# Value products in pairs and a ring of four probability tiles in a fused transformer kernel's first attention

## The chip, the cores and the metric

The kernel runs on one core of a Trainium2 chip. The metric is the device time of one launch in microseconds, as the median of several runs. A profile is one execution taken by the hardware profiler; its span runs from the first to the last instruction, and the time of the same execution is a little longer.

## The reference

Four transformer layers with modulated norms work on x of shape 4 x 1024 x 128 in float32; each layer is an attention followed by a feed-forward part. The change is in the first attention alone:

```python
Q = (X @ Wq).reshape(n, s, 16, 64)          # n = 4 batches, s = 1024 tokens
K = (X @ Wk).reshape(n, s, 16, 64)
V = (X @ Wv).reshape(n, s, 16, 64)
attn = softmax(einsum('bshe,bthe->bsth', Q, K / sqrt(64)), axis=2)
A = einsum('bsth,bthe->bshe', attn, V).reshape(n, s, 1024)
return X + gelu(A) @ Wpost
```

It has 16 heads of width 64 and no causal mask, so that every query meets all 1024 keys.

## The kernel before

`program` runs eight sublayers one after the other. The first, `attention0` (line 2121 on), begins with a norm and a transpose, and then runs one block in which every engine has its own program. The program loops over 4 batches and, inside, over 8 pairs of heads: 32 bodies in all. A body works on one head pair and has two halves, c = 0 and c = 1, one for each 512 queries. Ahead of the loop stand the projections and the first half's eight scores of the first pair, so that each body finds the scores of its first half done.

What TensorE does in a body, by the names that the lists of the order use:

- At its start the value projection of the pair (line 2283), eight small products into the two banks `blk_ps`, which VectorE and ScalarE copy to `vst` (lines 2414 and 2342).
- `("B", kt)`, `blocks`, line 2265: eight 128x128 transposes of the probabilities of key tile kt, four for each head. The first four go to bank `blk_ps[0]`, which VectorE copies to `blk` (line 2422), the other four to `blk_ps[1]`, which ScalarE copies (line 2350). Each set of four waits for the copy of its bank's tile before (`s_ed`, `s_ea`).
- `("W", kt)`, `weigh`, line 2252: two products in the code, four matmul records in the profile, of the values of tile kt with the transposed probabilities in `blk`, summed over the eight key tiles in bank `at_ps`. It waits for both copies of its tile.
- `("S", n)`, `score`, line 2239: four matmuls, scores of 128 queries against all keys, to `score_ps[n % 2]`, two buffers of two banks. VectorE takes the maximum (`maximum`, line 2382), then ScalarE the exponential with its sum (`exponentiate`, line 2325). Score n waits until the exponential of score n - 2 is done (`s_P`). The first half makes the scores of the second half; the second half makes those of the next body's first half.
- `("P", n)`, `project`, line 2227: one of the four projections of the next head pair (queries and keys, for each of two heads), through the same two buffers. ScalarE takes the high part (`split_high`, line 2320), VectorE the low part (`split_low`, lines 2374 and 2377).
- At each half's end the product with `diag` (line 2300) that spreads the inverse sums over the rows; GpSimd made `diag` (line 2212) after VectorE's reciprocal (`invert_sums`, line 2389), which stands behind the copy of tile 0. VectorE then normalises (`normalise`, lines 2394 and 2396).

The order is written out by hand in two lists, `first` and `second` (lines 2174 to 2182), which TensorE, VectorE and ScalarE all unroll; VectorE and ScalarE skip the entries W. Before, the two halves are:

```
first:  B0 S0  B1 S1 W0  B2 S2 W1  B3 S3 W2  B4 S4 W3  B5 S5 W4  B6 S6 W5  B7 S7 W6 W7
second: B0 P0  B1 P1 W0  B2 P2 W1  B3 P3 W2  B4 S0 W3 S1  B5 S2 W4 S3  B6 S4 W5 S5  B7 S6 W6 S7 W7
```

`blk` holds two key tiles of both heads; tile kt lies at `2 * (kt % 2)`. `s_pv` counts the products of W, two a tile. It starts at 4 (line 2402), so that the copy of tile kt waits for W of tile kt - 2, and the copies of `vst` wait until all W of the body before are done. SyncE's queue loads the weights of the next pair: `wqk` once the four projections are made, `wv` behind the value projection.

Of the kernel before, what the change touches and what calls it, by code (L numbers as in the profile page):

```python
# [17 lines left out]
ACT = mybir.ActivationFunctionType  # L18
AX = mybir.AxisListType.X

P = 128
BATCH = 4
SEQ = 1024
TILES = SEQ // P
# [3 lines left out]
CH = 512  # L28
# [2093 lines left out]
def attention0(nc, t, sem, d):  # L2122
# [13 lines left out]
    NS, NB = 8, 16  # L2136
# [9 lines left out]
    s_ed, s_ea = sem("a0_blocks_by_vector"), sem("a0_blocks_by_scalar")  # L2146
    s_pv = sem("a0_values_weighted")
# [6 lines left out]
    with ExitStack() as ctx:  # L2154
        def sb(n, s, dt=F32):
            return ctx.enter_context(nc.sbuf_tensor(f"a0_{n}", s, dt))
# [6 lines left out]
        nmax, sums, rec = sb("nmax", [P, 2 * NS]), sb("sums", [P, 2, NS]), sb("rec", [P, 2, NS])  # L2163
        diag = sb("diag", [P, NS, P])
        spread = sb("spread", [P, CH])
        blk = sb("blk", [P, 4, CH])
        at = sb("at", [P, PAIRS, SEQ])
        score_ps = [t.PS[:, 2 * k:2 * k + 2, :].rearrange("p b f -> p (b f)") for k in range(2)]
        blk_ps = [t.PS[:, 4 + k, :] for k in range(2)]
# [3 lines left out]

        first, second = [], []
        for kt in range(TILES):
            weighed = [("W", kt - 1)] if kt else []
            first += [("B", kt), ("S", kt)] + weighed
            second += [("B", kt)] + ([("P", kt)] + weighed if kt < 4 else
                                     [("S", 2 * kt - 8)] + weighed + [("S", 2 * kt - 7)])
        first.append(("W", TILES - 1))  # L2180
        second.append(("W", TILES - 1))
        orders = [first, second]

        def load(sp):
# [5 lines left out]
        with nc.Block() as block:  # L2190
# [25 lines left out]
            def _(pe):  # L2216
# [26 lines left out]
                def weigh(it, c, kt):  # L2243
                    U = 2 * it + c
                    if kt == 0:
                        pe.wait_ge(s_at, U + 1)
                        pe.wait_ge(s_vd, it + 1)
                        pe.wait_ge(s_va, it + 1)
                    pe.wait_ge(s_ed, U * TILES + kt + 2)
                    pe.wait_ge(s_ea, U * TILES + kt + 2)  # L2250
                    for j in range(2):
                        pe.matmul(at_ps[WIDE * j:WIDE * (j + 1), :], vst[:, kt, WIDE * j:WIDE * (j + 1)],  # L2252
                                  blk[:, 2 * (kt % 2) + j, :], start=(kt == 0), stop=(kt == TILES - 1),
                                  skip_group_check=True).then_inc(s_pv, 1)

                def blocks(it, c, kt):
# [17 lines left out]
                with pe.Fori(0, BATCH) as b:  # L2274
                    with pe.Fori(0, PAIRS) as p:
                        it = b * PAIRS + p
# [9 lines left out]
                        for c in range(2):  # L2286
# [12 lines left out]
                            for j in range(2):  # L2299
                                mm = pe.matmul(rec_ps[WIDE * j:WIDE * (j + 1), :], ones[:],  # L2300
                                               diag[:, 4 * j:4 * j + 4, :].rearrange("p i f -> p (i f)"),
                                               start=True, stop=True, skip_group_check=True)
# [3 lines left out]
                    for k in range(PAIRS):  # L2306
                        pe.wait_ge(s_ge, b * PAIRS + k + 1)
                        for c in range(2):
                            mm = pe.matmul(t.PS[:, 6 + c, :], wo[:, k, :], at[:, k, c * CH:(c + 1) * CH],
                                           start=(k == 0), stop=(k == PAIRS - 1))  # L2310
# [3 lines left out]
            @block.scalar  # L2314
            def _(act):
                def split_high(J, k):
                    h, r = k // 2, k % 2
                    act.wait_ge(s_pj, J * 4 + k + 1)
                    dst = (qs, kh)[r][:, h, :]
                    act.activation(dst, score_ps[r], ACT.Copy, scale=scale if r == 0 else 1.0).then_inc(s_hi, 1)  # L2320

                def exponentiate(J, c, n):
                    j, i = n // 4, n % 4
                    act.wait_ge(s_mx, J * 2 * NS + NS * c + n + 1)
                    act.activation(probs[c][:, j, i, :], score_ps[n % 2], ACT.Exp,  # L2325
                                   bias=nmax[:, NS * c + n:NS * c + n + 1],
                                   accum_out=sums[:, c, n:n + 1]).then_inc(s_P, 1)

                act.sem_inc(s_P, 2)
                act.sem_inc(s_ea, 1)  # L2330
                for k in range(4):
                    split_high(0, k)
                for n in range(NS):
                    exponentiate(0, 0, n)
                with act.Fori(0, BATCH) as b:
                    act.wait_ge(s_vp, b * PAIRS * 2 + 1)
                    act.activation(hb[:], t.HT[:, bass.ds(b * SEQ, SEQ)], ACT.Copy).then_inc(s_hb, 1)
                    with act.Fori(0, PAIRS) as p:
                        it = b * PAIRS + p
                        act.wait_ge(s_vp, it * 2 + 3)  # L2340
                        act.wait_ge(s_pv, it * 2 * NB + 4)
                        act.activation(vst[:, 4:8, :].rearrange("p i f -> p (i f)"), blk_ps[1], ACT.Copy).then_inc(s_va, 1)
                        for c in range(2):
                            U = 2 * it + c
                            for what, n in orders[c]:
                                if what == "B":
                                    m = U * NB + 2 * n + 1
                                    act.wait_ge(s_T, m + 1 + 2 * NB)
                                    act.wait_ge(s_pv, m + 1)
                                    act.activation(blk[:, 2 * (n % 2) + 1, :], blk_ps[1], ACT.Copy).then_inc(s_ea, 1)  # L2350
                                elif what == "P":
                                    split_high(it + 1, n)
                                elif what == "S" and c == 0:
                                    if n == 0:
                                        act.wait_ge(s_T, it * 2 * NB + 2 * NB)
                                        act.wait_ge(s_rc, it * 2 + 1)
                                    exponentiate(it, 1, n)
                                elif what == "S":
                                    if n == 0:
                                        act.wait_ge(s_T, it * 2 * NB + 3 * NB)  # L2360
                                        act.wait_ge(s_rc, it * 2 + 2)
                                    exponentiate(it + 1, 0, n)
                    act.wait_ge(s_at, (b + 1) * PAIRS * 2 + 1)
                    for k in range(PAIRS):
                        act.activation(at[:, k, :], at[:, k, :], ACT.Gelu).then_inc(s_ge, 1)

            @block.vector
            def _(dve):
# [30 lines left out]
                dve.sem_inc(s_vp, 1)  # L2399
                dve.sem_inc(s_T, 2 * NB)  # L2400
                dve.sem_inc(s_ed, 1)
                dve.sem_inc(s_pv, 4)
                dve.sem_inc(s_rc, 1)
                dve.sem_inc(s_at, 1)
                for k in range(4):
# [3 lines left out]
                with dve.Fori(0, BATCH) as b:  # L2409
                    with dve.Fori(0, PAIRS) as p:  # L2410
                        it = b * PAIRS + p
                        dve.wait_ge(s_vp, it * 2 + 2)
                        dve.wait_ge(s_pv, it * 2 * NB + 4)
                        dve.tensor_copy(vst[:, 0:4, :].rearrange("p i f -> p (i f)"), blk_ps[0]).then_inc(s_vd, 1)
                        for c in range(2):
                            U = 2 * it + c
                            for what, n in orders[c]:
                                if what == "B":
                                    m = U * NB + 2 * n
                                    dve.wait_ge(s_T, m + 1 + 2 * NB)  # L2420
                                    dve.wait_ge(s_pv, m + 1)
                                    dve.tensor_copy(blk[:, 2 * (n % 2), :], blk_ps[0]).then_inc(s_ed, 1)  # L2422
                                    if n == 0:
                                        if c == 1:
                                            normalise(it, p, 0)
                                        invert_sums(it, c)
                                elif what == "P":
                                    split_low(it + 1, n)
                                elif what == "S" and c == 0:
                                    maximum(it, 1, n)  # L2430
                                elif what == "S":
                                    maximum(it + 1, 0, n)
                        normalise(it, p, 1)

                    dve.wait_ge(s_y, b + 1)
                    for c in range(2):
                        y = t.YT[:, bass.ds(b * SEQ + c * CH, CH)]
                        dve.tensor_tensor(y, t.PS[:, 6 + c, :], t.HT[:, bass.ds(b * SEQ + c * CH, CH)],
                                          ALU.add).then_inc(s_z, 1)
                    for c in range(2):  # L2440
                        dve.wait_ge(s_z, b * 2 + c + 1)
                        y = t.YT[:, bass.ds(b * SEQ + c * CH, CH)]
                        dve.tensor_scalar(y, y, t.MOD[:, 0, GATE_A, bass.ds(b, 1)], None, ALU.mult).then_inc(s_yt, 1)
# [156 lines left out]
```

## Time and profile before

| | us |
|---|---|
| median of three runs | 5098.07 |
| lowest and highest run | 5085.99, 5104.14 |
| the profiled execution, its time | 5113.55 |
| the profiled execution, its span | 5111.8 |

The profiled execution has 67,589 instructions. The first attention's loop fills the part of the span from about 76 to 2030 us; behind it come the seven other sublayers. A row of the timeline gives the start of a group of like instructions, its length from its first start to its last end, the engine, the line of the kernel, what it writes and reads, how many instructions it holds, and in brackets the idle time of the engine before it with what ended it. TensorE's matmuls are pipelined and their ends are modelled, so the groups overlap a little; starts are measured. In the names, `a_` stands for the attention's tiles.

### The profile page before, as it was taken

How to read it: one execution, taken by the hardware profiler on the slowest of the kernel's cores; microseconds unless marked ns; L12 is line 12 of the kernel's file. 1: busy time of each engine (PE TensorE's matmuls, PEld its weight loads, DVE VectorE, ACT ScalarE, POOL GpSimd, SP SyncE). 2: the span in 40 equal slices, each digit the busy share in tenths (PEclk: the TensorE clock that was granted, in tenths of full speed). 3: DMA queues.
4: the chain of work that ended last, by engine and by line, in shares of the span. 5: the costliest groups of instructions: out<-in, count | busy, mean ns of one | idle time of the engine just before them, and what ended most of it. 6: DMA issues, size and time to landing. Idle time of an engine off the chain costs nothing. (4 is left out here: it accounts for less than half of the span.)

```text
span 5111.8 us, 67589 instructions
## 1 busy us (share of the span) xinstructions
PE 4230.1 (83%) x21763; PEld 2228.2 (44%) x21763; DVE 3134.4 (61%) x6680; ACT 2383.1 (47%) x4327; POOL 784.3 (15%) x795
## 2 busy tenths in 40 slices
PE   6999999999999998794788896975788875995146
PEld 4555555555555554442333333332333334442035
DVE  5666566656666665444777666754676767227943
ACT  4555555555555554342455563522566551442012
POOL 0000000000000000232111212311222110330222
PEclk9999999999999999797788897986888887997558
DMA  1000000000000000000011100001110100000022
GB/s 41 5 6 5 5 5 5 7 3 7 5 5 5 6 5 11 9 8 30 35 50 45 44 19 14 8 15 43 44 43 28 46 20 1 11 7 4 0 85 75
DMA packets 68975, 103.30 MB, mean 20 GB/s; under 512 B 12736, under 2 KB 52288, under 8 KB 63808
## 3 DMA queue, kind: packets, MB, share of 16 engines
q1 hardware_dynamic: 66752, 96.92, 5.7%
q0 software_dynamic: 2048, 4.20, 0.3%
q8 instruction: 92, 1.51, 0.1%
q14 instruction: 83, 0.68, 0.0%
HBM read 75.01 MB, written 27.00 MB: 20 GB/s over the span
## 5 line engine op out<-in xcount | busy, mean ns | idle before, releaser
L1987 ACT ACTIVATE a_p<-PS 128x512 f32<-128x512 f32 (+3 forms) x1536 | 670.8, 491 | 475.7 <-PE PS L1878 467.5
L2325 ACT ACTIVATE a_p<-PS,a_nmax 128x1024 f32<-128x1024 f32 x520 | 580.0, 1115 | 478.9 <-DVE a_nmax L2382 465.4
L2382 DVE TENSOR_REDUCE a_nmax<-PS 128x1 f32<-128x1024 f32 x520 | 636.9, 1225 | 252.8 <-PE PS L2239 250.1
L2062 DVE TENSOR_REDUCE a_nmax<-PS 128x2 f32<-128x1024 f32 (+3 forms) x640 | 571.9, 902 | 324.9 <-PE PS L1888 319.1
L2265 PEld LDWEIGHTS PS<-ident,a_p 128*128 128x128 f32 x4096 | 451.5, 141 | 312.4 <-issue 241.3
L2265 PE MATMUL PS<-ident,a_p 128*128 128x128 f32 x4096 | 550.6, 277 | 12.5 <-issue 11.8
L2252 PE MATMUL PS<-a_blk,a_vst 128*64 128x512 f32 x2048 | 545.3, 616 | 0.0
L1878 PE MATMUL PS<-a_qs,a_ks 64*128 64x512 f32 (+3 forms) x1536 | 437.9, 484 | 121.7 <-DMA a_qs<-a_nmaxt 80.7
L2422 DVE COPY a_blk<-PS 128x512 f32<-128x512 f32 x512 | 352.0, 687 | 188.6 <-PE PS L2265 186.6
L1888 PE MATMUL PS<-a_ks,a_qs 64*128 64x512 f32 (+3 forms) x1536 | 357.8, 415 | 110.9 <-DMA a_qs<-a_qs 86.8
L1915 PE MATMUL PS<-a_p,a_vst 128*32 128x256 f32 (+2 forms) x4608 | 417.8, 438 | 13.9 <-ACT a_at L1995 12.2
L1878 PEld LDWEIGHTS PS<-a_qs,a_ks 64*128 64x128 f32 x1536 | 193.2, 205 | 484.0 <-ACT a_p L1987 300.6
L2212 POOL TENSOR_TENSOR a_diag<-ident,a_rec 128x1024 f32<-128x1024 f32 x64 | 121.5, 1898 | 1814.0 <-DVE a_rec L2389 1814.0
L2350 ACT ACTIVATE a_blk<-PS 128x512 f32<-128x512 f32 x512 | 302.8, 591 | 175.7 <-PE PS L2265 175.7
L2239 PE MATMUL PS<-a_kh,a_qs 128*128 128x512 f32 x1040 | 371.3, 438 | 5.2 <-ACT a_p L2325 4.1
L2239 PE MATMUL PS<-a_kl,a_qs 128*128 128x512 f32 x1040 | 325.6, 394 | 0.0
L2066 DVE CUSTOM_DVE_ANT_0 PS<-PS,a_mask 128x128 f32<-128x128 f32 x1024 | 275.5, 311 | 40.0 <-PE PS L1888 39.4
L1852 POOL TENSOR_SCALAR_AFFINE_SELECT a_p<-a_p 128x512 f32<-128x512 f32 x256 | 163.2, 637 | 854.6 <-ACT a_p L1987 854.5
L2227 PE MATMUL PS<-HT,a_wqk 128*128 (+1 forms) x528 | 249.9, 596 | 2.1 <-POOL a_ones L2207 1.4
L1888 PEld LDWEIGHTS PS<-a_ks,a_qs 64*128 64x128 f32 x1536 | 187.5, 218 | 139.8 <-DMA a_qs<-a_qs 87.3
L429 PE MATMUL PS<-f_h,f_w 128*128 128x512 f32 x512 | 240.8, 594 | 2.6 <-DVE f_h L477 2.4
L2239 PEld LDWEIGHTS PS<-a_kl,a_qs 128*128 128x128 f32 x1040 | 195.2, 188 | 44.9
(356 smaller groups left out, 5756.3 us busy)
## 6 DMA issues: line engine op xcount, KB each, us to landing
a_qs<-a_split SPq DMA_DIRECT2D x128, 128.0 KB
a_ks<-a_split SPq DMA_DIRECT2D x64, 256.0 KB
a_wqk<-in_L_qk SPq DMA_DIRECT2D x33, 256.0 KB, 2.6
a_split<-a_high SPq DMA_DIRECT2D x16, 512.0 KB
a_split<-a_low SPq DMA_DIRECT2D x16, 512.0 KB
f_w<-in_L_w SPq DMA_DIRECT2D x32, 128.0 KB, 2.1
a_qs<-a_nmaxt SPq DMA_DIRECT2D x256, 4.0 KB
f_sel_f<-in_gate_rows SPq DMA_DIRECT2D x3, 1024.0 KB, 4.8
```

Of the source, the lines that this page charges most:

```text
L1878: pe.matmul(tp[:, 0:WIDTH[s]], ks[r:r + ROWS, it % STACKS, p, kt * P:(kt + 1) * P], qs[r:r + ROWS, it % STACKS, p, (c + 1) * CH - WIDTH[s] ...
L1888: mm = pe.matmul(ps[:, h, 0:WIDTH[s]], qs[r:r + ROWS, new % STACKS, p, i * P:(i + 1) * P], ks[r:r + ROWS, new % STACKS, p, k0:k0 + WIDTH[s ...
L1915: mm = pe.matmul(at_ps[32 * j:32 * j + 32, CH - WIDTH[s] + q0:CH - WIDTH[s] + q1], vst[:, b % 2, kt, (g * J + j) * K9:(g * J + j) * K9 + 3 ...
L1987: act.activation(probs[:, x % RING, j, 0:WIDTH[s]], filled(("T", it, s, j))[:, 0:WIDTH[s]], ACT.Exp, scale=scale).then_inc(s_tf, 1)
L2062: last = dve.tensor_reduce(nm[:, it % 2, place, 2 * p:2 * p + 2, i % 4], ps[:, :, 0:rest], AX, ALU.max, negate=True)
L2239: mm = pe.matmul(score_ps[n % 2][:, g * CH:(g + 1) * CH], q, part[:, j, g * CH:(g + 1) * CH], start=(part is kh), stop=(part is kl))
L2252: pe.matmul(at_ps[WIDE * j:WIDE * (j + 1), :], vst[:, kt, WIDE * j:WIDE * (j + 1)], blk[:, 2 * (kt % 2) + j, :], start=(kt == 0), stop=(kt ...
L2265: mm = pe.transpose(blk_ps[j][:, i * P:(i + 1) * P], probs[c][:, j, i, kt * P:(kt + 1) * P], t.ident[:])
L2325: act.activation(probs[c][:, j, i, :], score_ps[n % 2], ACT.Exp, bias=nmax[:, NS * c + n:NS * c + n + 1], accum_out=sums[:, c, n:n + 1]).t ...
L2350: act.activation(blk[:, 2 * (n % 2) + 1, :], blk_ps[1], ACT.Copy).then_inc(s_ea, 1)
L2382: dve.tensor_reduce(nmax[:, NS * c + n:NS * c + n + 1], score_ps[n % 2], AX, ALU.max, negate=True).then_inc(s_mx, 1)
L2422: dve.tensor_copy(blk[:, 2 * (n % 2), :], blk_ps[0]).then_inc(s_ed, 1)
```

## The change

W is no longer issued behind each tile from the second on. Behind tiles 2, 4 and 6 the products of the two tiles before are made in one go, and those of tiles 6 and 7 at the half's end. In `second`, from tile 4 on, they stand between the two scores, as W did before:

```
first:  B0 S0  B1 S1  B2 S2 W0 W1  B3 S3  B4 S4 W2 W3  B5 S5  B6 S6 W4 W5  B7 S7 W6 W7
second: B0 P0  B1 P1  B2 P2 W0 W1  B3 P3  B4 S0 W2 W3 S1  B5 S2 S3  B6 S4 W4 W5 S5  B7 S6 S7 W6 W7
```

`blk` grows from two key tiles to four (from 4 x 512 to 8 x 512 floats a partition), tile kt lies at `2 * (kt % 4)`, and the counter `s_pv` starts at 8, so that the copy of tile kt waits for W of tile kt - 4. The number of instructions stays the same.

```diff
--- before.py
+++ after.py
@@ -2163,7 +2163,7 @@
         nmax, sums, rec = sb("nmax", [P, 2 * NS]), sb("sums", [P, 2, NS]), sb("rec", [P, 2, NS])
         diag = sb("diag", [P, NS, P])
         spread = sb("spread", [P, CH])
-        blk = sb("blk", [P, 4, CH])
+        blk = sb("blk", [P, 8, CH])
         at = sb("at", [P, PAIRS, SEQ])
         score_ps = [t.PS[:, 2 * k:2 * k + 2, :].rearrange("p b f -> p (b f)") for k in range(2)]
         blk_ps = [t.PS[:, 4 + k, :] for k in range(2)]
@@ -2173,12 +2173,12 @@
 
         first, second = [], []
         for kt in range(TILES):
-            weighed = [("W", kt - 1)] if kt else []
+            weighed = [("W", kt - 2), ("W", kt - 1)] if kt and kt % 2 == 0 else []
             first += [("B", kt), ("S", kt)] + weighed
             second += [("B", kt)] + ([("P", kt)] + weighed if kt < 4 else
                                      [("S", 2 * kt - 8)] + weighed + [("S", 2 * kt - 7)])
-        first.append(("W", TILES - 1))
-        second.append(("W", TILES - 1))
+        first += [("W", TILES - 2), ("W", TILES - 1)]
+        second += [("W", TILES - 2), ("W", TILES - 1)]
         orders = [first, second]
 
         def load(sp):
@@ -2250,7 +2250,7 @@
                     pe.wait_ge(s_ea, U * TILES + kt + 2)
                     for j in range(2):
                         pe.matmul(at_ps[WIDE * j:WIDE * (j + 1), :], vst[:, kt, WIDE * j:WIDE * (j + 1)],
-                                  blk[:, 2 * (kt % 2) + j, :], start=(kt == 0), stop=(kt == TILES - 1),
+                                  blk[:, 2 * (kt % 4) + j, :], start=(kt == 0), stop=(kt == TILES - 1),
                                   skip_group_check=True).then_inc(s_pv, 1)
 
                 def blocks(it, c, kt):
@@ -2338,7 +2338,7 @@
                     with act.Fori(0, PAIRS) as p:
                         it = b * PAIRS + p
                         act.wait_ge(s_vp, it * 2 + 3)
-                        act.wait_ge(s_pv, it * 2 * NB + 4)
+                        act.wait_ge(s_pv, it * 2 * NB + 8)
                         act.activation(vst[:, 4:8, :].rearrange("p i f -> p (i f)"), blk_ps[1], ACT.Copy).then_inc(s_va, 1)
                         for c in range(2):
                             U = 2 * it + c
@@ -2347,7 +2347,7 @@
                                     m = U * NB + 2 * n + 1
                                     act.wait_ge(s_T, m + 1 + 2 * NB)
                                     act.wait_ge(s_pv, m + 1)
-                                    act.activation(blk[:, 2 * (n % 2) + 1, :], blk_ps[1], ACT.Copy).then_inc(s_ea, 1)
+                                    act.activation(blk[:, 2 * (n % 4) + 1, :], blk_ps[1], ACT.Copy).then_inc(s_ea, 1)
                                 elif what == "P":
                                     split_high(it + 1, n)
                                 elif what == "S" and c == 0:
@@ -2399,7 +2399,7 @@
                 dve.sem_inc(s_vp, 1)
                 dve.sem_inc(s_T, 2 * NB)
                 dve.sem_inc(s_ed, 1)
-                dve.sem_inc(s_pv, 4)
+                dve.sem_inc(s_pv, 8)
                 dve.sem_inc(s_rc, 1)
                 dve.sem_inc(s_at, 1)
                 for k in range(4):
@@ -2410,7 +2410,7 @@
                     with dve.Fori(0, PAIRS) as p:
                         it = b * PAIRS + p
                         dve.wait_ge(s_vp, it * 2 + 2)
-                        dve.wait_ge(s_pv, it * 2 * NB + 4)
+                        dve.wait_ge(s_pv, it * 2 * NB + 8)
                         dve.tensor_copy(vst[:, 0:4, :].rearrange("p i f -> p (i f)"), blk_ps[0]).then_inc(s_vd, 1)
                         for c in range(2):
                             U = 2 * it + c
@@ -2419,7 +2419,7 @@
                                     m = U * NB + 2 * n
                                     dve.wait_ge(s_T, m + 1 + 2 * NB)
                                     dve.wait_ge(s_pv, m + 1)
-                                    dve.tensor_copy(blk[:, 2 * (n % 2), :], blk_ps[0]).then_inc(s_ed, 1)
+                                    dve.tensor_copy(blk[:, 2 * (n % 4), :], blk_ps[0]).then_inc(s_ed, 1)
                                     if n == 0:
                                         if c == 1:
                                             normalise(it, p, 0)
```

## Rows read from the trace of the kernel before

**Rows 1.** The page's table of engines: busy us (share of the span) xinstructions

```profile
PE 4230.1 (83%) x21763; PEld 2228.2 (44%) x21763; DVE 3134.4 (61%) x6680; ACT 2383.1 (47%) x4327; POOL 784.3 (15%) x795
```

**Rows 2.** One body: window, length, PE, PEld, DVE, ACT, POOL busy (x), PEclk, DMA

```profile
798.51:856.81 58.30, 57.88 (x299) 32.82 (x297) 38.48 (x43) 32.35 (x54) 3.80 (x2) 1.00 0.02 6
```

**Rows 3.** Timeline, TensorE, first half: start, length (us), line, out<-in, xcount, [idle before <-releaser]

```profile
801.80 0.71 PE L2239 MATMUL PS<-a_kh,a_qs 128*128 128x512 f32 x2
...
802.82 1.04 PE L2265 MATMUL PS<-ident,a_p 128*128 128x128 f32 x8
803.61 0.70 PE L2239 MATMUL PS<-a_kh,a_qs 128*128 128x512 f32 x2
...
804.71 1.08 PE L2252 MATMUL PS<-a_blk,a_vst 128*64 128x512 f32 x4
805.72 1.10 PE L2265 MATMUL PS<-ident,a_p 128*128 128x128 f32 x8
806.57 0.71 PE L2239 MATMUL PS<-a_kh,a_qs 128*128 128x512 f32 x2
...
807.68 1.08 PE L2252 MATMUL PS<-a_blk,a_vst 128*64 128x512 f32 x4
```

**Rows 4.** Timeline, TensorE, end of the first half

```profile
822.49 1.94 PE L2252 MATMUL PS<-a_blk,a_vst 128*64 128x512 f32 x8
```

**Rows 5.** Timeline, TensorE, second half, by the projections

```profile
826.15 1.88 PE L2227 MATMUL PS<-HT,a_wqk 128*128 x4
827.87 1.04 PE L2265 MATMUL PS<-ident,a_p 128*128 128x128 f32 x8
828.74 1.88 PE L2227 MATMUL PS<-HT,a_wqk 128*128 x4
830.55 1.08 PE L2252 MATMUL PS<-a_blk,a_vst 128*64 128x512 f32 x4
831.56 1.09 PE L2265 MATMUL PS<-ident,a_p 128*128 128x128 f32 x8
```

**Rows 6.** Timeline, TensorE, second half, by the scores

```profile
842.02 0.73 PE L2239 MATMUL PS<-a_kh,a_qs 128*128 128x512 f32 x2
...
843.06 1.03 PE L2265 MATMUL PS<-ident,a_p 128*128 128x128 f32 x8
843.85 0.71 PE L2239 MATMUL PS<-a_kh,a_qs 128*128 128x512 f32 x2
...
844.95 1.08 PE L2252 MATMUL PS<-a_blk,a_vst 128*64 128x512 f32 x4
845.96 0.73 PE L2239 MATMUL PS<-a_kh,a_qs 128*128 128x512 f32 x2
```

**Rows 7.** Timeline, VectorE and ScalarE, first half

```profile
804.16 0.68 DVE L2422 COPY a_blk<-PS 128x512 f32<-128x512 f32 x1
804.28 1.11 ACT L2325 ACTIVATE a_p<-PS,a_nmax 128x1024 f32<-128x1024 f32 x1 [1.52 <-DVE a_nmax L2382]
...
805.38 0.59 ACT L2350 ACTIVATE a_blk<-PS 128x512 f32<-128x512 f32 x1
```

**Rows 8.** Timeline, VectorE, second half

```profile
829.12 1.23 DVE L2374 SCALAR_TENSOR_TENSOR a_qs<-PS,a_qs 64x1024 fp32r<-64x1024 f32 x1 [0.89 <-ACT a_qs L2320]
...
830.38 0.69 DVE L2422 COPY a_blk<-PS 128x512 f32<-128x512 f32 x1
```

**Rows 9.** Timeline, the eight scores ahead of the loop

```profile
60.72 0.73 PE L2239 MATMUL PS<-a_kh,a_qs 128*128 128x512 f32 x2 [1.17 <-ACT a_p L2325]
...
63.22 1.11 ACT L2325 ACTIVATE a_p<-PS,a_nmax 128x1024 f32<-128x1024 f32 x1 [1.16 <-DVE a_nmax L2382]
...
64.47 0.73 PE L2239 MATMUL PS<-a_kh,a_qs 128*128 128x512 f32 x2 [1.17 <-ACT a_p L2325]
```

**Rows 10.** Busy time by stretch: ahead of the loop, start of the loop

```profile
56.60:70.10 13.50, 8.88 (x30) 5.17 (x31) 9.12 (x8) 8.95 (x14) 0.00 (x0) 1.00 0.07 19
76.00:105.00 29.00, 28.89 (x153) 18.45 (x154) 16.01 (x18) 14.24 (x25) 1.89 (x1) 0.93 0.01 3
```

## The prediction

> **What bounds the kernel now.** I read the page's table of engines first: TensorE is the busiest engine of the whole program [rows 1]. The chain that ended last is of no help here, since it names only work at the end of the program, far behind the first attention. So I went to the first attention by stretches. Its loop body runs 32 times (4 batches by 8 head pairs), and one body took 58.30 us, with TensorE busy for 57.88 of them, VectorE for 38.48 and ScalarE for 32.35, at a full granted clock [rows 2]. 32 bodies are 1866 us of the profiled execution's 5113.55 (span 5111.8). TensorE sets the pace of this loop, so the change is worth what it does to the starts of TensorE's groups, and nothing elsewhere: no other stage is touched.
>
> I use short names. T is the eight transposes of a key tile (line 2265), S a block of scores (2239, four matmuls), P a projection (2227), W the value products of one key tile (2252, four records), R the products that spread the inverse sums (2300). A cost is the time from the start of a group to the start of the next one in the timeline, since TensorE's ends are modelled.
>
> **What fewer joins give.** In the first half of a body (c = 0) T costs 0.79 us behind S and 0.85 behind W; S costs about 1.10 ahead of W (803.61 to 804.71, and 1.11 at 806.57); W costs 1.01 ahead of T (804.71 to 805.72) [rows 3]. S ahead of T costs 1.02 (801.80 to 802.82) [rows 3], in the second half 1.04 (842.02 to 843.06) [rows 6]. Four W records last 1.08 and the eight of the pair that stands at the end of the half today last 1.94 [rows 3, 4]: the second W of a pair costs 0.86. A W alone between S and T is S 1.11 + W 1.01 + T 0.85 = 2.97; taken out and put into a pair it is 1.02 + 0.79 + 0.86 = 2.67. One join less is worth **0.30 us**, if nobody waits. Beside a projection it is the same: 1.81 + 1.01 + 0.85 against 1.72 + 0.79 + 0.86 [rows 3, 5] gives 0.30. Between two scores S 1.10 + W 1.01 = 2.11 [rows 6]; two scores in a row without a wait are shown nowhere, so they lie between four matmuls at W's pace (0.86) and the 1.04 of S ahead of T, and I take the latter: 1.04 + 0.86, a gain of 0.21.
>
> Before, a body has 7 groups of W in its first half and 8 in its second; after, 4 and 4. The full gain is 5 x 0.30 + 2 x 0.21 = 1.9 us a body.
>
> The Trainium skill ("TensorE: Matmul & The Clock Gate", section "Back-to-back issue gap") gives a spacing that hangs on the columns alone, about 0.216 us at 512. By it a group of four takes 0.86 wherever it stands and joins are free. The trace agrees inside a pair and disagrees at the join (1.01), so the sum here goes by the rows.
>
> **What W covers today.** The waits of the changed order follow from three queues, each of which works in order. W stood where TensorE would otherwise ask for something that VectorE and ScalarE had not yet made.
>
> *T2, first half.* The order T1 S1 W0 T2 becomes T1 S1 T2. S1 starts at 803.61, so T2 could start at 803.61 + 1.02 = 804.63. Its first four transposes overwrite a bank that VectorE copies until 804.16 + 0.68 = 804.84, the other four one that ScalarE copies until 805.38 + 0.59 = 805.97, because that copy is queued behind the exponential that began at 804.28 [rows 7]. T2 starts at 804.89, its second part at about 806.02, and S2 0.36 behind that (0.79 less the 0.43 of four transposes), at 806.38 instead of 806.57 [rows 3]. The order gains 0.19 there and pays 0.86 when W0 joins W1 behind S2: **+0.67**. W2 and W4, taken from behind S3 and S5, give 0.30 each: their T4 and T6 have a pair of W between them and the score whose exponential holds up the copy, so I see no wait. First half: +0.07.
>
> *T2, second half.* P1 starts at 828.74; T2 could start 1.72 later, at 830.46 [rows 5]. VectorE copies the tile before from 830.38 to 831.07, having first made the low part of the projection from 829.12 on [rows 8]. T2 starts at 831.12 instead of 831.56: 0.44 gained, 0.06 more on T, 0.86 paid later: **+0.36**. W2, taken from behind P3, gives 0.30 with no wait behind it.
>
> *S3 and S7, second half.* Two score buffers are used in turn: S3 may not begin before the exponential of S1 has read its buffer. The run of eight scores ahead of the loop shows that cycle bare: score at 60.72, its exponential on ScalarE at 63.22, released by VectorE's maximum, the next score in this buffer at 64.47, released by ScalarE: 3.75 us [rows 9]. Today S1 to S3 takes 3.94 (842.02 T5 S2 W4 to 845.96) [rows 6], so the wait is covered with 0.19 to spare. Without W4 the matmuls would need 1.04 + 0.79 + 1.04 = 2.87; S3 waits about 0.88 and comes 3.75 behind S1. Gained 0.19, paid 0.86 when W4 joins W5: **+0.67**. S5, S6 and S7 repeat it: +0.67. S4 comes 3.74 behind S2, so it too is at its limit (0.01), and S5 has a pair ahead of it.
>
> Sum of a body: 0.07 + 0.36 - 0.30 + 0.67 + 0.67 = **+1.47 us**; times 32, +47 us.
>
> **What costs nothing.** The ring of four takes the waits of the copies for blk from two tiles back to four; no copy waits there today, the W it asks for being older than the T it also asks for, and in the changed order W0 and W1 are still issued ahead of T3, so the copies of tile 4 find their place free. Start values 4 and 8 of the counter of W say the same at a body's start: all W of the body before are done. No instruction and no DMA is added; the wqk load starts behind P3 and is wanted a body later, the wv load starts behind the value projection; GpSimd's diagonals start from VectorE's copy of T0 in each half, which doesn't move. At a half's end W6 and W7 stand as they do today or a little closer, and R follows.
>
> **Against the runs.** 5113.55 + 47 = 5160.6 for the profiled execution. It was 15.5 us above the median of the three runs (5098.07, from 5085.99 to 5104.14), so I forecast **5145 us** for the median, 0.9% more. About 0.3% (15 us, 0.48 us a body) is what a measurement of this kernel can tell from no change.
>
> **Bounds.** Each of the four waits rests on starts read to 0.01 us, but what TensorE needs to get going again behind a wait is shown only in the run ahead of the loop. If each costs 0.15 less than I have, the body gains 0.6 back (+0.87, +28 us, 5126); if each costs 0.15 more, +2.07, +66 us, 5164. The runs' own spread is about 10 us either way. The unseen score to score time changes nothing in the forecast, being inside the wait for anything below 1.92.
>
> **Rivals.**
> 1. *Joins win.* If TensorE doesn't catch up with the two other engines, all 1.9 us stay: -61 us, **5037**. It decides at S3 and S7: the score buffer would have to come free within 2.87 us of its score instead of 3.75. For it: VectorE and ScalarE are busy for only 66% and 55% of a body [rows 2]. Against it: the bare cycle [rows 9] has both of them unhindered and still takes 3.75. It is latency, not load. Chance 0.07.
> 2. *About even.* The waits cost a third of a microsecond each less than I have it, so that joins and waits cancel: +0.1 us a body, 5101. The nearest rows give no such error. Chance 0.08.
> 3. *The clock.* The waits could lower TensorE's granted clock. The stretch at the loop's start was granted 0.93 over 29 us [rows 10]; at that grant 1866 us become 2006, +140 on top of mine, **5285**. Against it: in the run ahead of the loop TensorE was busy for 8.88 of 13.50 us, with a wait at every second score, and the grant was 1.00 [rows 10]. Chance 0.03.
> 4. *Waits alone.* If joins were free and only the waits were left, the three gains of 0.30 in my sum would go: +2.37 a body, +76 us, **5174**. W to T taking 1.01 where four matmuls in a pair take 0.86 speaks against it [rows 3, 4]. Chance 0.02. The Trainium skill's spacing by columns ("TensorE: Matmul & The Clock Gate", "Back-to-back issue gap") would have it so.
> 5. *The edit does not do what it says* I exclude: the orders are lists that all three engines unroll, and W is the only entry that moves.
>
> My case holds 0.80. Slower by over 0.3%: 0.80 + 0.05 less a little of its own low end, 0.84; within 0.3%: 0.09; faster: 0.07. The range is 5108 to 5175: my bounds with the runs' spread, up to the fourth rival and down into the even case; it leaves out the first rival, the lower half of the second and the third, 0.14 in all, and a few hundredths of my own case.
>
> **What the profile after would show.** A body of about 59.8 us instead of 58.30, the first half 0.1 longer and the second 1.4. W in groups of eight records. Idle time of TensorE at four places in a body: ahead of or within T2 of each half (released by VectorE and ScalarE's copies, line 2422 and 2350), and ahead of S3 and S7 of the second half (released by ScalarE's exponential, line 2325), near 3 us in sum less what the modelled ends hide. S1 to S3 3.75 apart. Granted clock as before. I would be wrong if S3 started straight behind S2, if a body were shorter than 58.3, or if TensorE's idle time in the loop stayed at 0.4 us a body.

## The result and the profile after

The changed kernel takes 5144.93 us (median of four runs, 5141.99 to 5151.95), the kernel before 5100.45 (four runs, 5085.99 to 5104.14). The ratio is 1.0088, with a 95% interval from 1.0075 to 1.0102: 44.5 us or 0.9% slower, where 5145 us was forecast. That the forecast and the median agree to 0.1 us is chance: the four runs spread over 10 us, and the median of the kernel before moved by 2.4 us with its fourth run.

The page's table of engines after the change, to be held against [rows 1]. TensorE's busy time is lower and its share of the span too; the time went into waiting.

```profile
PE 4182.3 (81%) x21727; PEld 2252.2 (44%) x21763; DVE 3120.6 (61%) x6680; ACT 2391.1 (47%) x4327; POOL 782.5 (15%) x795
```

One steady body of the loop, the columns as in [rows 2]: window, its length, busy time (instructions) of TensorE, its weight loads, VectorE, ScalarE, GpSimd, granted clock.

```profile
818.14:878.02 59.88, 56.85 (x298) 33.66 (x296) 38.06 (x43) 32.61 (x53) 3.79 (x2) 1.00 0.02 5
```

The body grew from 58.30 to 59.88 us while TensorE's busy time in it fell by 1.03. VectorE's and ScalarE's hardly moved (38.06 and 32.61, before 38.48 and 32.35). The granted clock is 1.00 as before.

Who made TensorE wait between 600 and 900 us, some five bodies: engine, tile and line waited for, releaser, us in total, times, longest.

```profile
PE PS L2239 <- ACT a_p L2325: 7.6, 10, 0.8
PE PS L2265 <- DVE a_blk L2422: 2.5, 5, 0.5
PE PS L2265 <- ACT a_blk L2350: 2.4, 5, 0.5
PE PS L2265 <- issue: 2.1, 5, 0.4
```

Before, only the last of these four rows is there (2.1 us in the same window, ahead of T0). The three new ones are the places that the prediction named: scores behind ScalarE's exponential, transposes behind VectorE's copy, transposes behind ScalarE's copy. The profile shows less than the full wait each time, because the modelled end of the group before reaches into it; lengths are therefore read from starts. By the starts shown below, the waits of a body are 1.02 (T2 of the first half: 2.83 instead of 1.81), 0.67 (T2 of the second half: 2.39 instead of 1.72) and twice 0.89 (S3 and S7: 3.76 instead of 2.87), some 3.5 us in all.

*T2 of the first half*, TensorE's timeline from S1 on, the counterpart of [rows 3]:

```profile
823.23 0.70 PE L2239 MATMUL PS<-a_kh,a_qs 128*128 128x512 f32 x2
...
824.52 0.65 PE L2265 MATMUL PS<-ident,a_p 128*128 128x128 f32 x4
825.64 0.66 PE L2265 MATMUL PS<-ident,a_p 128*128 128x128 f32 x4 [0.47 <-ACT a_blk L2350]
826.06 0.70 PE L2239 MATMUL PS<-a_kh,a_qs 128*128 128x512 f32 x2
...
827.16 1.94 PE L2252 MATMUL PS<-a_blk,a_vst 128*64 128x512 f32 x8
829.03 1.09 PE L2265 MATMUL PS<-ident,a_p 128*128 128x128 f32 x8
```

T2 is torn in two. Its first four transposes start at 824.52 and its last four at 825.64, released by ScalarE's copy. The other two engines in that stretch, as [rows 7] before:

```profile
823.78 0.68 DVE L2422 COPY a_blk<-PS 128x512 f32<-128x512 f32 x1
823.90 1.11 ACT L2325 ACTIVATE a_p<-PS,a_nmax 128x1024 f32<-128x1024 f32 x1 [1.51 <-DVE a_nmax L2382]
...
825.00 0.59 ACT L2350 ACTIVATE a_blk<-PS 128x512 f32<-128x512 f32 x1
```

VectorE's copy ends at 823.78 + 0.68 = 824.46, 0.06 ahead of the first part. ScalarE's copy waits in its queue behind the exponential of 823.90 and ends at 825.00 + 0.59 = 825.59, 0.05 ahead of the second part. S1 to S2 takes 2.83 us, against 2.96 before, when W0 ran in this place. The eight records of W0 and W1 follow S2 and last 1.94, and W to T is 829.03 - 827.16 = 1.87 for the pair.

*T2 of the second half*, the counterpart of [rows 5]: P1, T2, P2.

```profile
848.47 1.88 PE L2227 MATMUL PS<-HT,a_wqk 128*128 x4
850.86 1.09 PE L2265 MATMUL PS<-ident,a_p 128*128 128x128 f32 x8 [0.51 <-DVE a_blk L2422]
851.79 1.88 PE L2227 MATMUL PS<-HT,a_wqk 128*128 x4
```

P1 to T2 takes 2.39 us, released by VectorE's copy; TensorE could have been there after 1.72.

*S3 of the second half*, the counterpart of [rows 6]: S1, T5, S2, S3.

```profile
861.88 0.74 PE L2239 MATMUL PS<-a_kh,a_qs 128*128 128x512 f32 x2
...
862.92 1.04 PE L2265 MATMUL PS<-ident,a_p 128*128 128x128 f32 x8
863.71 0.70 PE L2239 MATMUL PS<-a_kh,a_qs 128*128 128x512 f32 x2
...
865.64 0.73 PE L2239 MATMUL PS<-a_kh,a_qs 128*128 128x512 f32 x2 [0.76 <-ACT a_p L2325]
```

S1 to S3 takes 3.76 us. S2 needs about 1.0 us, and then TensorE stands still until the exponential of S1 has left the buffer. S5 to S7 is the same (3.75).

### The profile page after: what moved, and what is told of

Read it like the earlier page. It is cut to its first block and busy times, and to the rows that moved or that the text cites. A ratio compares the mean times of both kernels' runs of the same rounds, so it can differ in the third digit from the quotient of the medians.

```text
span 5142.0 us, 67553 instructions
## 1 busy us (share of the span) xinstructions
PE 4182.3 (81%) x21727; PEld 2252.2 (44%) x21763; DVE 3120.6 (61%) x6680; ACT 2391.1 (47%) x4327; POOL 782.5 (15%) x795
## 5 line engine op out<-in xcount | busy, mean ns | idle before, releaser
L2252 PE MATMUL PS<-a_blk,a_vst 128*64 128x512 f32 x2048 | 495.9, 605 | 0.0
L2252 PEld LDWEIGHTS PS<-a_blk,a_vst 128*64 128x64 f32 x2048 | 124.0, 136 | 251.9 <-issue 224.4
```

## The experiments

Body lengths are the distances between the starts of the value projection (line 2283, or 2278 where the lists are written out) in the one trace of each kernel, and the first half is the distance from there to the first R; in steady bodies they repeat within 0.02 us, far finer than the runs' medians, so that parts of 0.1 us can be told apart. All of them, measured:

| kernel | body, us | first half | rows of TensorE's waits besides T0's |
|---|---|---|---|
| before | 58.30 | 25.75 | none |
| after | 59.89 | 25.86 | T2, T2, S3, S7 |
| ring only | 58.30 | 25.75 | none |
| first half only | 58.40 | 25.85 | T2 of the first half |
| projections only | 58.42 | 25.74 | T2 of the second half |
| scores only | 59.64 | 25.73 | S3, S7 |
| before, short maximum | 58.30 | 25.74 | none |
| after, short maximum | 57.49 | 25.06 | T2 of the second half |
| before, filled pause | 58.30 | 25.75 | none |
| before, filled pause, again | 58.30 | 25.75 | none |
| covered order | 56.77 | 24.83 | none |
| covered order, filled pause | 56.77 | 24.83 | none |

### The ring alone

```diff
-            weighed = [("W", kt - 2), ("W", kt - 1)] if kt and kt % 2 == 0 else []
+            weighed = [("W", kt - 1)] if kt else []
...
-        first += [("W", TILES - 2), ("W", TILES - 1)]
-        second += [("W", TILES - 2), ("W", TILES - 1)]
+        first.append(("W", TILES - 1))
+        second.append(("W", TILES - 1))
```

> The ring of four and the start value 8, with the order of before. Theory (the waits come from the order alone): body 58.30 us, no idle time of TensorE beyond the 0.4 us ahead of T0, ratio to before 1.000 within 0.002. Rival (the larger ring or its counter costs the time): body near 59.88, ratio near 1.009.

Measured: body 58.30, no new wait, ratio 1.0012 (1.0000 to 1.0024). The ring of four and its start value cost nothing in the loop. The loop and its last output product took 1951.20 us against 1951.24 before, so what little the ratio shows lies elsewhere and is no more than the measurement tells from nothing.

### The change in three parts

In these kernels the two lists are written out, so the lines of the attention behind them stand 5 higher than before (T is 2260, S 2234). The ring of four is in all of them. The diffs show the new lines alone; those that built the lists before are left out. The first:

```diff
+        first, second = ([(step[0], int(step[1])) for step in half.split()] for half in (
+            "B0 S0 B1 S1 B2 S2 W0 W1 B3 S3 B4 S4 W2 W3 B5 S5 B6 S6 W4 W5 B7 S7 W6 W7",
+            "B0 P0 B1 P1 W0 B2 P2 W1 B3 P3 W2 B4 S0 W3 S1 B5 S2 W4 S3 B6 S4 W5 S5 B7 S6 W6 S7 W7"))
```

> Pairs in the first half alone, second half as before. Theory: one wait, within T2 of the first half, about 0.7 to 1.0 us, nearly paid by two joins of 0.30 and 0.19 of slack: the first half goes from 25.75 to 25.85 us, the body from 58.30 to 58.40. Rival (the excess of 1.58 us a body is spread evenly over the seven groups of W that were moved): three of seven, body 58.98.

Measured: body 58.40, first half 25.85 (a single run, 5102.88 us). TensorE's waits over the same 300 us:

```profile
PE PS L2260 <- ACT a_blk L2345: 2.4, 5, 0.5
PE PS L2260 <- issue: 2.1, 5, 0.4
```

One new wait, in T2, ended by ScalarE's copy (line 2345 here). The forecast of +0.10 holds to 0.01 and the even spread (58.98) is out.

```diff
+            "B0 S0 B1 S1 W0 B2 S2 W1 B3 S3 W2 B4 S4 W3 B5 S5 W4 B6 S6 W5 B7 S7 W6 W7",
+            "B0 P0 B1 P1 B2 P2 W0 W1 B3 P3 B4 S0 W2 W3 S1 B5 S2 W4 S3 B6 S4 W5 S5 B7 S6 W6 S7 W7"))
```

> In the second half, pairs behind P2 and behind S0 alone; the rest as before. Theory: one wait of about 0.5 us ahead of T2 of the second half, body 58.30 + 0.36 + 0.06 - 0.30 = 58.42. Rival (spread evenly): two of seven, body 58.75.

Measured: body 58.42 (a single run, 5099.21 us), and one new wait, ended by VectorE's copy:

```profile
PE PS L2260 <- DVE a_blk L2417: 3.1, 6, 0.5
PE PS L2260 <- issue: 2.1, 5, 0.4
```

```diff
+            "B0 S0 B1 S1 W0 B2 S2 W1 B3 S3 W2 B4 S4 W3 B5 S5 W4 B6 S6 W5 B7 S7 W6 W7",
+            "B0 P0 B1 P1 W0 B2 P2 W1 B3 P3 W2 B4 S0 W3 S1 B5 S2 S3 B6 S4 W4 W5 S5 B7 S6 S7 W6 W7"))
```

> In the second half, the products are taken from between S2 and S3 and between S6 and S7 alone; the rest as before. Theory: nearly the whole loss sits here: S1 to S3 and S5 to S7 3.75 us each instead of 3.94, waits of about 0.8 us ahead of S3 and S7 ended by ScalarE's exponential, body 58.30 + 0.67 + 0.67 = 59.64. Rival (spread evenly): two of seven, body 58.75. For the batch's end: with a pair ahead of the last R the pause ahead of the output product is about 2.7 us instead of 3.06; if that is what keeps the clock, the product takes 14.0 us in most batches instead of 15.7.

Measured (a single run, 5149.36 us): two value projections in a row, 697.04 - 637.40 = 59.64 us, and the waits of the same window as above.

```profile
637.40 2.05 PE L2278 MATMUL PS<-a_wv,a_hb 128*128 128x128 f32 x16
...
697.04 2.05 PE L2278 MATMUL PS<-a_wv,a_hb 128*128 128x128 f32 x16
```

```profile
PE PS L2234 <- ACT a_p L2320: 7.6, 10, 0.8
PE PS L2260 <- issue: 2.1, 5, 0.4
```

This part alone is 1.34 of the three parts' 0.10 + 0.12 + 1.34 = 1.56 us; together, in the changed kernel, they make 1.59. The parts add up to within 0.03 us, so they hardly work on each other. The last expectation failed: with the same pause ahead of the output product as in the changed kernel (R to product 3.75 us), the product took 15.7, 15.5, 15.7 and 15.7 us, not 14.0.

### Taking the wait's cause away

Both orders were run with a shorter maximum. These kernels take the maximum over 256 of 1024 keys and scale the scores by 1/64 more, so they leave work out. VectorE's maximum took 0.42 us in them instead of 1.23.

```diff
-    scale = WIDE ** -0.5
+    scale = WIDE ** -0.5 / 64
...
-                    dve.tensor_reduce(nmax[:, NS * c + n:NS * c + n + 1], score_ps[n % 2], AX, ALU.max,
+                    dve.tensor_reduce(nmax[:, NS * c + n:NS * c + n + 1], score_ps[n % 2][:, 0:256], AX, ALU.max,
```

> Leaves work out: the maximum is taken over 256 of the 1024 keys, and the scores are scaled by 1/64 more, so that the exponentials stay small. Order of before. VectorE's maximum goes from 1.23 to about 0.45 us (the 1024 elements in proportion, and some 0.15 fixed). Theory: the chain of score, maximum and exponential is covered by W in this order, so the body stays at 58.30 and the ratio at 1.000 within 0.002. Rival (VectorE's load is on the path of this order already): 16 scores a body by 0.78, up to 12 us less a body.

> The same cut with the order of the change. Theory: S1 to S3 can't be shorter than 2.87 us by TensorE and 2.97 by the chain, so the waits ahead of S3 and S7 shrink from 0.8 to 0.1 us each, the one in T2 of the first half from about 1.0 to 0.2, and the one ahead of T2 of the second half (behind the low part, not a maximum) stays at 0.5: body 59.88 - 1.5 - 0.8 = 57.6, which is 0.7 below the body of before; ratio to before about 0.995. Rival (pairs are themselves slower on TensorE): no more than the waits' 2.3 us shown could go and the body stays above 58.3.

Measured: in the order of before the body stays at 58.30 and the ratio is 0.9985 (0.9972 to 0.9999). In the order of the change the body falls from 59.89 to 57.49, and the ratio to the kernel before is 0.9942 (0.9923 to 0.9961). TensorE's waits that are left in the changed order:

```profile
PE PS L2265 <- DVE a_blk L2422: 2.5, 5, 0.5
PE PS L2265 <- issue: 2.1, 5, 0.4
```

No row is left for the waits on ScalarE. By the starts 0.1 us of each is still there at the scores (S1 to S3 takes 2.97 us, where TensorE alone needs 2.87) and 0.2 in T2 of the first half (S1 to S2 2.02 instead of 1.81), as was expected. The wait behind VectorE's copy in T2 of the second half, which waits for a low part and not for a maximum, is still there with the same 2.5 us. So one and the same shortening is worth nothing before and 2.4 us a body after, and with it the change wins. The pairs are not slower on TensorE; the chain of score, maximum and exponential is what they ran into. What the first of the two kernels gained (0.9985) doesn't lie in its steady bodies; in its trace two of the four output products took 14.0 us instead of 15.7, the pause ahead of all four was 0.34 shorter, and the whole loop 6.2 us.

### An order that joins only where nobody waits

```diff
+            "B0 S0 B1 S1 W0 B2 S2 B3 S3 W1 W2 B4 S4 B5 S5 W3 W4 B6 S6 B7 S7 W5 W6 W7",
+            "B0 P0 B1 P1 W0 W1 B2 P2 B3 P3 W2 B4 S0 S1 B5 W3 W4 S2 S3 B6 W5 S4 S5 B7 W6 S6 S7 W7"))
```

> Ring of four, order of T, S and P as before, W moved so that every place that needs cover has one and joins go only where nobody waits: first half W0 behind S1, then W1 W2 behind S3, W3 W4 behind S5, W5 W6 W7 at the end; second half W0 W1 behind P1, W2 behind P3, S0 S1 in a row, W3 W4 ahead of S2 S3, W5 ahead of S4 S5, W6 ahead of S6 S7, W7 at the end. Theory: no idle time of TensorE but the 0.4 ahead of T0; with the group costs of the prediction the body takes 56.95 us, 1.35 less than before, 43 us in all: ratio 0.9915. Rival (a wait I don't see takes a cover's place): body at or above 58.3.

Measured: 5058.91 us against 5101.94, ratio 0.9918 (0.9904 to 0.9932), **0.8% faster than the kernel before**. The only wait of TensorE between 600 and 900 us:

```profile
PE PS L2260 <- issue: 2.1, 5, 0.4
```

In the second half two scores stand in a row, and the cover stands ahead of the couple instead of within it. TensorE's timeline: S0, S1; then W3 and W4, S2, S3.

```profile
882.44 0.70 PE L2234 MATMUL PS<-a_kh,a_qs 128*128 128x512 f32 x2
...
883.46 0.62 PE L2234 MATMUL PS<-a_kh,a_qs 128*128 128x512 f32 x2
...
885.34 1.94 PE L2247 MATMUL PS<-a_blk,a_vst 128*64 128x512 f32 x8
887.21 0.74 PE L2234 MATMUL PS<-a_kh,a_qs 128*128 128x512 f32 x2
...
888.26 0.62 PE L2234 MATMUL PS<-a_kh,a_qs 128*128 128x512 f32 x2
```

S0 to S1 takes 1.02 and S2 to S3 1.05 without a wait, since W3 and W4 between S1 and S2 give ScalarE the time for both buffers. The body is 56.77, 0.18 shorter than expected; the expectation had to guess the cost of some neighbours (T ahead of W, 0.96 here) that no kernel had shown. This order has ten groups of W in a body, where the kernel before has 15 and the changed one eight.

### The pause at the batch's end

Between the last R of a batch and the output product (line 2309) TensorE waits for VectorE's normalisation and ScalarE's first Gelu. Ahead of the Gelu ScalarE also loads a table (1.28 us), queued behind its last exponential. Granted clock (the third figure from the end) in the first 2.75 us of that product, the next 3, and over all of it, in the kernel before:

```profile
547.25:550.00 2.75, 2.75 (x4) 1.21 (x5) 0.00 (x0) 2.75 (x4) 0.00 (x0) 0.61 0.00 0
550.00:553.00 3.00, 3.00 (x7) 1.27 (x6) 0.00 (x0) 3.00 (x5) 0.00 (x0) 0.79 0.00 0
547.25:562.95 15.70, 15.70 (x32) 6.57 (x32) 0.00 (x0) 8.91 (x9) 0.00 (x0) 0.89 0.01 1
```

And in the changed kernel over the first and the last of its four output products:

```profile
562.21:576.21 14.00, 14.00 (x32) 5.99 (x32) 0.00 (x0) 8.91 (x9) 0.00 (x0) 1.00 0.01 1
2058.47:2074.17 15.70, 15.70 (x32) 6.57 (x32) 0.00 (x0) 6.57 (x7) 0.00 (x0) 0.89 0.00 0
```

The granted clock of a row is the mean of a stretch. Taken as a mix of full clock (2.4 GHz) and half (1.2 GHz), 0.61 of 2.75 us is 2.1 us at half and 0.79 of 3 us is 1.3; from 547.90 to 551.20 the trace gives 0.50. These 3.4 us at half clock cost 1.7. At full clock the product takes 14.0 us, with one such fall inside it 15.7. It fell in all four batches before, and in one of four after. The test puts work into the pause of the kernel before:

```diff
                     pe.wait_ge(s_wo, 16)
+                    for k in range(3):
+                        pe.matmul(blk_ps[0], wo[:, 0, :], wo[:, 0:4, :].rearrange("p k f -> p (k f)"),
+                                  start=True, stop=True)
```

> The kernel before with three extra products (wo by wo, 128x512, result unused) put in TensorE's pause between the last R of a batch and the output product. Theory (a pause without matmuls ahead of the output product costs the clock): granted clock 1.00 instead of 0.89 over the output product, which takes 14.0 us instead of 15.7 in all four batches; 4 x 1.7 = 6.8 us less, ratio 0.9987. Rival (the output product's waits for the Gelu set its length): no change, ratio 1.000, and the product still at 15.7.

R, the filling (line 2307) and the output product (2312) in this kernel:

```profile
543.50 1.03 PE L2300 MATMUL PS<-a_diag,a_ones 128*64 128x512 f32 x4
544.46 2.84 PE L2307 MATMUL PS<-a_wo 128*128 128x512 f32 x6
547.59 14.00 PE L2312 MATMUL PS<-a_at,a_wo 128*128 128x512 f32 x32 [0.29 <-ACT a_at L2368]
```

The filling leaves 0.29 us of the pause, the product starts as late behind R as before (4.09 us) and takes 14.0 us in all four batches, at a granted clock of 1.00 in the first. The ratio was 0.9968 (0.9955 to 0.9980), more than the loop explains: from the first value projection to the last product's end it took 1945.36 us, 5.9 less than before. The four products give 6.8 of it. The filling doesn't keep the clock up behind the product, where TensorE waits another 2.4 us for VectorE ahead of the next batch: the first body of the second, third and fourth batch took 58.23, 59.55 and 59.42 us, in the kernel before 58.22, 59.85 and 58.23, so that 0.9 us went back. Since the ratio says more than the loop, the same kernel was run again.

> The filled pause on the kernel before once more, since its ratio of 0.9968 (16 us) was more than the 5.9 us that the loop of the profiled execution shows. Theory (the rest was variation of the other stages): ratio near 0.9988, product at 14.0 in all batches. Rival (the filling helps something outside the loop): ratio at or below 0.997 again.

The product again took 14.0 us in all four batches, the loop 1945.31 us, and the ratio was 0.9984 (0.9971 to 0.9996). The 5.9 us (0.9988) are inside that interval, and the first ratio is best read as in part chance; that the filling helps outside the loop is not shown.

At last the filling on top of the covered order, the same three lines:

> The covered order with the three filling products in the pause at each batch's end. In the covered order the output product took 17.0, 14.0, 17.0 and 16.8 us in the four batches. Theory (the pause costs the clock): 14.0 in all four at a granted clock of 1.00, 8.8 us less than the covered order, bodies unchanged at 56.77; ratio to before about 0.990. Rival (the product's length hangs on something else): lengths as mixed as without the filling.

Measured: 5053.24 us against 5102.15, ratio **0.9891** (0.9872 to 0.9909). Bodies at 56.77, all four products at 14.0, and the loop 1896.26 us instead of 1906.60: 8.8 us in the products, most of the rest in the first bodies of the batches. This is the best kernel of the study, 1.1% below the one before. Its interval overlaps that of the covered order without the filling, so the 10 us between the two rest on the traces and not on the medians.

## Why the prediction was right

*The joins.* The worth of a join (0.30 us) was read from rows of both kinds, and the second W of a pair was put at 0.86. After the change the pair ahead of T takes 1.87 (827.16 to 829.03), which is 1.01 + 0.86. The kernel with the short maximum shows the gain without most of the waits: 0.81 below before. So the rival of waits alone is out. The Trainium skill ("TensorE: Matmul & The Clock Gate", section "Back-to-back issue gap") gives the spacing by columns for an isolated matmul, and says that in a stream the weight loads count too. The prediction held it against a stream as if it were for one; taken so, it would have left joins without a gain, and the rows (1.01 at a join, 0.86 inside a pair) don't agree.

*T2 of the first half* was put at S1 to S2 = 2.77 and took 2.83. The end of both copies was hit to 0.01 us; what failed is the term behind them. I had costed the transposes behind the wait as those behind a score (0.79), and they cost as much as behind W (0.85).

*T2 of the second half* was put 2.38 behind P1 and came at 2.39. The same 0.06 was missed there: T2 to P2 is 0.93 and not 0.87. These two terms are the 0.12 by which a body, forecast at 59.77, came out at 59.89. They are 3.8 us over 32 bodies.

*S3 and S7* were put 3.75 behind S1 and S5 and came at 3.76. This was the main term, 1.34 of 1.47, and the experiment with that part alone gave 1.34. The time of two scores in a row, left open between 0.86 and 1.04, is 1.02 to 1.05 by the covered order.

*What costs nothing* held for the ring, its counter and the loads: the ring alone gave the same body. It did not hold for the batch's end, which the prediction passed over with a sentence on W6 and W7. With W6 behind S7, the last R comes later against the exponential of S7, and the time from R to the output product shrank from 4.09 to 3.75. In the kernel before, ScalarE's first Gelu began at 546.14, when its table load ended (544.85 + 1.28 = 546.13), 0.4 us after the normalisation (545.07 + 0.69 = 545.76). In the changed kernel the load was over at 560.56, and the Gelu began at 561.10, straight behind the normalisation (560.37 + 0.69 = 561.06). And in three of four batches the clock didn't fall inside the product, 1.7 us each. The sum for the loop is 32 x 1.59 = 50.9, less 4 x 0.34, less 3 x 1.7, which makes 44.4; the trace has 1995.63 - 1951.24 = 44.4. The forecast of 47 was thus near for two reasons that partly cancel: bodies under-costed by 3.8 us and 6.5 us given back where I had looked for nothing. Which batches keep the clock doesn't follow from this pause: the part with the scores alone has the same 3.75 and lost it in all four. So up to 5 us of the loop's time may differ between executions; how much it does in the unprofiled runs isn't shown. The spans of the two profiled executions differ by 30.2 us and not by 44.4, since the one before spent 14 us more outside the loop; the prediction had allowed for that when it took off the 15.5 us between its profiled execution and its median.

*The rivals.* That joins win fails at the place it named: the buffer comes free after 3.76 us, not 2.87. It was also right about the condition, since the shortened maximum nearly met it (2.97), and the change then won. The clock rival is out inside the bodies (1.00). About even is out by the interval.

## What to carry to other kernels

Before work is moved away from between two steps of the busiest engine, ask what the other engines finish in that time; here 1 us of products hid a chain of 3.75 us between two scores with 0.19 to spare, and four groups of products moved off such places cost 3.5 us of waits, against an estimated 1.9 won by the joins. A low busy share of the other engines (66% and 55%) says nothing on this: it was latency through two queues. Joins are worth having where the next step's inputs are long done, and an order that takes out five joins instead of seven, but keeps a cover ahead of each couple of scores, took 1.5 us a body away instead of adding 1.6.

## What was not expected of the hardware

In the kernel before, the output product at each batch's end followed a pause of TensorE of 3.06 us and lost 1.7 us to the clock: in the first batch it ran its first 0.6 us at full clock, then about 3.4 us at the lower of the two levels (1.2 instead of 2.4 GHz), by the rows above. The length of the pause doesn't settle it. In the unfilled kernels, one execution each:

| R to product, us | kernels | output products, us |
|---|---|---|
| 3.75 | after | 14.0, 14.0, 14.0, 15.7 |
| 3.75 | scores only | 15.7, 15.5, 15.7, 15.7 |
| 3.75 | before, short maximum | 14.0, 15.7, 14.0, 15.7 |
| 3.75 | after, short maximum | 15.7 in all four |
| 4.09 | before, ring only, first half only, projections only | 15.4 to 17.1 in all 16 |
| 4.29 | covered order | 17.0, 14.0, 17.0, 16.8 |

With the pause filled by three products it took 14.0 in all 12 batches of the three runs, so the work in the pause is what keeps the clock up there; behind the product the clock still fell in some batches. What decides in the unfilled case stays open.
